# The last pass over the banded attention gets its own copy of the loop's body, and the closing stage moves into the block before it

## The diff under test

Two parts.

1. The loop over the superblocks stops one short (`Fori(0, NSB - 2)`), and superblock 7 gets its own written copy, `turn(NSB - 1, True)`, on PE, ACT, DVE and POOL, with plain numbers for `sb`, `u` and `G`. In it everything made ahead for superblock 8 is left out: the projections, their reads, rotations and carries in units 6 and 7 (`ends`), the scores, maxima, exponentials and transposes of groups past the last (`past_end`), and the copies of the next superblock's x and mask (`high_x`, `low_x`, `take_x`, `mask0`). Two waits are exchanged for ones that still come (in `turn_sums` and `add_out`). In units 6 and 7 POOL's `spread` now stands behind that unit's scatters.
2. `last_stage` is gone; its SP and DVE lists are appended to those of the second experts' block. SP waits itself for the scatters of `yt` (`put`) and then fetches. The waits between SP and DVE stay.

```diff
         def ends(sb, c):
             return isinstance(sb, int) and sb == NSB - 1 and c >= CHUNKS - 2
         def past_end(G):
             return isinstance(G, int) and G > LAST
...
 # PE, turn(sb, routed)
-                        else:
+                        elif not past_end(G + 3):
                             scores((c + 1) % CHUNKS, b - 1, u + 1, G + 3)
...
-                        transposes((b + 1) % SB_TILES, G + 1)
-                        if b == 0:
+                        if not past_end(G + 1):
+                            transposes((b + 1) % SB_TILES, G + 1)
+                        if b == 0 and not ends(sb, c):
...
                             project_q(v, vc, vsb)
...
-                            turn_sums(u)
+                            turn_sums(u, ends(sb, c))
...
             turn(0, False)
-            with pe.Fori(0, NSB - 1) as i:
+            with pe.Fori(0, NSB - 2) as i:
                 turn(i + 1, True)
+            turn(NSB - 1, True)
 # POOL
-                    unit(v, vc, vsb, spreads=True)
+                    if not ends(sb, c):
+                        unit(v, vc, vsb, spreads=True)
...
                     if routed and c == 7:
                         rt.scatter(pool, sb - 1, (2, 3))
+                    if ends(sb, c):
+                        spread(u, c)
 # second experts' block, SP
             rounds(sp, turn)
+            if result is not None:
+                for k in range(STEP):
+                    sp.wait_ge(put[k], 32 * (nth + 1) * ROUNDS)
+                fetch_outputs(sp, s, got)
+                for i in range(NSB):
+                    sp.wait_ge(summed, START + i + 1)
+                    r = slice(i * SB_TILES, (i + 1) * SB_TILES)
+                    sp.dma_start(tokens[:, r, :], s.x[:, r, :]).then_inc(s.s_out, 16)
+                sp.wait_ge(s.s_out, 16 * NSB)
 # second experts' block, DVE, at its end
+            if result is not None:
+                ch = Chain(dve, s.signals["last"]["chain"])
+                for i in range(NSB):
+                    combine(nc, ch, s, got, i, 2)
+                    dve.sem_inc(summed, 1)
```

More of the change, by code:

```diff
@@ L673, in units, with ends, past_end @@
             return u, u + 2, (c + 2) % CHUNKS, (sb if c + 2 < CHUNKS else sb + 1)
+        def ends(sb, c):
+            return isinstance(sb, int) and sb == NSB - 1 and c >= CHUNKS - 2
+        LAST = SB_TILES * CHUNKS * NSB - 1
+        def past_end(G):
+            return isinstance(G, int) and G > LAST
         ROOT, TURN, LOGITS, EXPS, COUNT = (2, 2), (3, 2), (3, 3), (4, 0), (5, 2)
@@ L745, in values, with turn_sums @@
                 ins.then_inc(S["pv"], 1)
-            def turn_sums(u):
+            def turn_sums(u, unprojected):
                 pe.wait_ge(S["rb"], START + u + 1)
-                pe.wait_ge(S["v_sb"], START + u + 3 + CHUNKS)
+                if unprojected:
+                    pe.wait_ge(S["r_sb"], START + u)
+                else:
+                    pe.wait_ge(S["v_sb"], START + u + 3 + CHUNKS)
                 for t in range(SB_TILES):
@@ L805, in turn @@
                             project_q(v, vc, vsb)
-                        if b == 1:
+                        if b == 1 and not ends(sb, c):
                             project_k(v, vc, vsb)
-                        if b == 2:
+                        if b == 2 and not ends(sb, c):
                             if vc == 0:
@@ L879, in turn @@
                             rt.exponentials(act, sb - 1)
-                        if b == 0:
+                        if b == 0 and not ends(sb, c):
                             read_q(v, vc)
-                        if b == 1:
+                        if b == 1 and not ends(sb, c):
                             read_k(v, vc)
-                        if b == 2 and c == 4:
+                        if b == 2 and c == 4 and not ends(sb, CHUNKS - 1):
                             act.wait_ge(S["k_ps"], START + CHUNKS * sb)
@@ L890, in _ @@
             turn(0, False)
-            with act.Fori(0, NSB - 1) as i:
+            with act.Fori(0, NSB - 2) as i:
                 turn(i + 1, True)
+            turn(NSB - 1, True)
         @block.vector
@@ L941, in add_out @@
                 dve.wait_ge(S["out"], START + CHUNKS * sb + 1)
-                dve.wait_ge(S["xs"], START + sb + 1)
+                if isinstance(sb, int) and sb == NSB:
+                    dve.wait_ge(S["rb"], START + CHUNKS * (NSB - 1) + 3)
+                else:
+                    dve.wait_ge(S["xs"], START + sb + 1)
                 own = s.padded[:, bass.ts(sb, SB_TILES), :]
@@ L967, in turn @@
                         G = SB_TILES * u + b
-                        if b == 1 and c == CHUNKS - 1:
+                        if b == 1 and c == CHUNKS - 1 and not ends(sb, c):
                             ch.link(nc.vector.tensor_copy(mask0[:, :], masks[:, (sb + 1) % SB_PER_BATCH, :]))
@@ L979, in turn @@
                             rt.assign(dve, sb - 1, few)
-                        maxima(c, (b + 3) % SB_TILES, G + 3)
+                        if not past_end(G + 3):
+                            maxima(c, (b + 3) % SB_TILES, G + 3)
                         if b == 0:
@@ L1096, in turn @@
                         add_bias(sb)
-                    if vc == 0:
+                    if vc == 0 and not ends(sb, c):
                         pool.wait_ge(S["v_ps"], START + CHUNKS * (sb + 1))
                         take_x(sb + 1)
-                    if c == 5:
+                    if c == 5 and not ends(sb, CHUNKS - 1):
                         low_x(sb + 1)
-                    unit(v, vc, vsb, spreads=True)
+                    if not ends(sb, c):
+                        unit(v, vc, vsb, spreads=True)
                     if routed and c == 3:
@@ L1749, in bass_hybrid @@
         full_stage(nc, m, s)
[L1750 to L1777, removed]
+        expert_stage(nc, m, 3, s, out)
 def kernel(**inputs):
```

20 lines of the change are left out of this document (14 added, 6 removed).

## The program it belongs to

```python
x = x + banded_attention(norm(x))   # 16 heads of 64, a token sees its own block of 128 and the one before
x = x + experts(norm(x))            # 8 experts of width 512, the best 2 of each token, weighted and summed
x = x + full_attention(norm(x))     # one head of 128
x = x + experts(norm(x))
```

## Where the time went without the edit

| | us |
|---|---|
| median of 3 runs | 1553.63 |
| lowest and highest run | 1550.43 and 2271.89 |
| the profiled execution, whole | 1557.52 |
| its span, first to last instruction | 1555.8 |
| banded attention, from the block's start to its end | 28 to 810.4 |
| one looped superblock | 93 to 96 |
| second experts' block | 1352.0 to 1533.5 |
| last stage | 1533.6 to 1555.8 |

### Profiler output for the unedited kernel

How to read it: one execution, slowest core, us unless ns; L and a number is a source line. 1 busy time by engine, 2 the same in 40 slices (tenths; PEclk the granted TensorE clock), 3 DMA queues, 4 the chain that set the end, 5 groups by cost and what they waited for, 6 DMA issues and landing times. The chain is left out here.

```text
span 1555.8 us, 34583 instructions
## 1 busy us (share of the span) xinstructions
PE 1285.8 (83%) x9684; PEld 1011.7 (65%) x9684; DVE 1052.4 (68%) x3673; ACT 905.6 (58%) x2301; POOL 778.7 (50%) x812
## 2 busy tenths in 40 slices
PE   3999999999999999999963888809978885288890
PEld 2677766766776666766743888805765665288890
DVE  7566877878777776877754555566886788355563
ACT  2677768777776776767642444406765664144450
POOL 3566676685866768567562444500022422435451
PEclk9899999999999999999985999959998998599996
DMA  8999990000000000000013122130000000121215
GB/s 255 210 207 207 208 167 8 4 12 1 15 0 6 10 0 15 0 7 8 0 56 108 56 60 59 45 108 1 1 14 15 25 16 16 45 58 57 62 54 162
DMA packets 129396, 91.89 MB, mean 59 GB/s; under 512 B 9115, under 2 KB 122030, under 8 KB 128992
## 3 DMA queue, kind: packets, MB, share of 16 engines
q1 hardware_dynamic: 118080, 71.84, 21.6%
q0 software_dynamic: 9248, 16.94, 3.3%
q10 hardware_dynamic: 1920, 1.60, 0.3%
HBM read 30.86 MB, written 61.64 MB: 59 GB/s over the span
## 5 line engine op out<-in xcount | busy, mean ns | idle before, releaser
L905 DVE CUSTOM_DVE_ANT_0 sc<-ps,mask 128x256 f32<-128x256 f32 x518 | 199.2, 421 | 159.4 <-PE ps L720 137.1
L827 ACT ACTIVATE sc<-sc,mx 128x256 f32<-128x256 f32 x516 | 256.9, 501 | 38.8 <-DVE mx L905 38.2
L1055 POOL TENSOR_TENSOR rot<-rot,sin 128x512 f32<-128x512 f32 x132 | 183.6, 1391 | 185.9 <-DVE rot L914 185.9
L1202 POOL DMA_INDIRECT yt<-yo,xt x160 | 160.4, 1002 | 197.9 <-DVE yo L1302 169.4
L534 POOL DMA_INDIRECT xg<-r_xw,r_slot x128 | 126.6, 989 | 170.0 <-DVE r_slot L511 137.9
L835 ACT COPY pT<-pt 128x512 f32<-128x512 f32 x257 | 150.1, 584 | 104.0 <-PE pt L730 95.7
L720 PE MATMUL ps<-K,Q 64*128 64x256 f32 x1036 | 193.3, 436 | 14.7 <-DVE mx L905 14.7
L1262 ACT ACTIVATE hT<-ph,b 128x256 f32<-128x256 f32 x320 | 125.4, 475 | 87.0 <-PE ph L1225 87.0
L730 PE MATMUL pt<-ident,sc 128*128 128x128 f32 x1028 | 170.7, 289 | 1.8 <-ACT sc L827 1.6
L743 PE MATMUL po<-pT,V 128*64 128x128 f32 x2048 | 170.7, 288 | 0.0
L730 PEld LDWEIGHTS pt<-ident,sc 128*128 128x128 f32 x1028 | 109.3, 142 | 86.6 <-issue 58.5
(11 more groups left out here) (235 smaller groups left out, 2730.3 us busy)
## 6 DMA issues: line engine op xcount, KB each, us to landing
xg<-zeros SPq DMA_DIRECT2D x76, 520.0 KB, 9.9
xt<-xg SPq DMA_DIRECT2D x80, 130.0 KB, 2.1
got<-yt SPq DMA_DIRECT2D x32, 256.0 KB, 4.4
yt<-yo,xt POOLq DMA_INDIRECT x160, 2.3
xg<-r_xw,r_slot POOLq DMA_INDIRECT x128, 2.3
w<-in_w SPq DMA_DIRECT2D x1, 2048.0 KB, 8.1
out_x<-x SPq DMA_DIRECT2D x8, 256.0 KB, 4.3
x<-in_hidden SPq DMA_DIRECT2D x6, 256.0 KB, 8.2
```

The source lines that it names most:

```text
L827: nc.scalar.activation(sc[:, b, h, :], sc[:, b, h, :], ACT.Exp, scale=-1.0, bias=mx[:, b, h:h + 1], accum_out=ls[:, c % 2, b, h:h + 1]).th ...
L905: nc.vector.tensor_tensor_reduce(sc[:, b, h, :], ps[:, h, 0:2 * P], (mask0 if b == 0 else mask)[:, :], -float(HD) ** -0.5, 3e38, ALU.add, ...
L1055: nc.gpsimd.tensor_tensor(rot[:, which, :], rot[:, which, :], s.sin[:, pos(sb)], ALU.mult).then_inc(S["pool"], 1)
L1202: nc.gpsimd.indirect_dma_start(out=s.yt, out_offset=bass.IndirectOffsetOnAxis(ap=xt[:, k, r, HID:HID + 1].bitcast(U32), axis=0), in_=yo[:, ...
```

## A guess before measuring

PE was taken to pace the superblocks, POOL's DRAIN to end the banded attention, a chain without PE to fill the last stage. Terms 1.0+2.0+4.5+7.3+6.9=21.7 us, from the median 1553.6 to 1532; range 1524 to 1541.

## Timing with the edit

Change in run time: -1.3%.

Four runs of the changed kernel have a median of 1532.93 us (1529.88 to 1534.22), beside 1553.22 for the kernel before on the same chip. The ratio, taken against 1552.80, which is the median of the kernel before without its one outlier of 2271.89, is 0.9872, with a 95% interval of 0.9849 to 0.9896, so about 19.9 us less (16 to 23). Three repeats of it in later comparisons gave 0.9858, 0.9882 and 0.9871. The prediction said 1532 and 21.7 us less.

The account below looks back on a forecast made before the run.

Parts of the forecast that it names:

- loop's edge: Jump back into the loop, where ACT idles 2.09 us: straight code for the last superblock gives -1.0 us.
- unit 6: Next to last unit of superblock 7: without its projections 11.27 us become 9.3, -2.0 us.
- unit 7, to DVE's end: Last unit of superblock 7, last scores to DVE's last addition: 13.74 us become 9.2, -4.5 us.
- POOL behind DVE: End of the banded attention: POOL's DRAIN ends 0.6 us behind DVE instead of 7.9, -7.3 us.
- fold: Kernel's end: SP fetches once the scatters land, beside POOL's 6.6 us DRAIN; -6.9 us (6.6 to 7.1).
- the rule of 12 ns: Trainium skill's claim that frame DRAINs take about 12 ns on all engines; by it the change gives 15.6 us.
- PE's own times: Best case in unit 6: groups reach PE's 1.62, 1.62, 1.71 and 3.14 us, giving -2.8 us.
- The clock: Rival: TensorE's granted clock falls already in the last two units of superblock 7, +4 us, 1536; chance 0.10.
- the fold gives nothing: Rival, kernel's end: data need POOL's 6.6 us, or POOL's queue work holds up the fetches; 1539; chance 0.05.
- code must be fetched: Rival, copied superblock: 16 code loads each stop their engine 2.1 us, 34 us in all, 1566; chance 0.03.
- POOL's DRAIN stays the end by more: Rival, banded attention's end: later scatters or a held-up spread end the block up to 4 us later, 1536; chance 0.07.
- More gain: Rival: projections worth their full time, DRAIN hidden, routing on plain numbers quicker; 1528; chance 0.10.

Follow-up runs that it names:

- the copy alone: The kernel before with superblock 7 as written code, all work ahead still made, last stage as before; 1554.49 us, ratio 0.9982.
- part 2 alone: The kernel before with only the last stage folded into the second experts' block, loop over seven superblocks kept; 1548.96 us, ratio 0.9949.
- the copy without `low_x`: The kernel before with superblock 7 as written code, only POOL's low_x left out of it, last stage as before; 1558.45 us (one run).

## Afterwards

### Why the prediction was right

The total was right, and so were the mechanisms of the big terms. That 1532 was met within 1 us is luck in part: a gain in unit 5 that wasn't counted stood against smaller gains at the loop's edge and in the fold, and against 3.1 us lost in the second experts' block. Measured in the two profiled executions, from scores to scores as the prediction counts:

| term | predicted | measured | from |
|---|---|---|---|
| loop's edge | 1.0 | 0.3 | unit 0: 11.85 to 11.55 |
| unit 2 | 0 | 0.2 | |
| unit 5 | 0 | 3.3, some 1.5 of it the clock | 15.02 to 11.72 |
| unit 6 | 2.0 | 2.1 | 11.27 to 9.18 |
| unit 7, to DVE's end | 4.5 | 4.6 | 13.74 to 9.13 |
| POOL behind DVE | 7.3 | 7.8 | 7.95 to 0.15 |
| fold | 6.9 | 6.1 | 29.2 to 23.1, from the last landing |
| second experts' block | 0 | -3.1 | 175.0 to 178.1, to the last landing |

Without the clock in unit 5 these add up to 19.8 us, beside 19.9 from the medians; the stages in between vary by 1 or 2 us as well, so that close a match is chance too.

*POOL's DRAIN* held as a rate: 4.7 us behind POOL's last instruction for 57 DMAs, 6.575 for 80, 8.54 for 104. Its end was predicted 0.6 us behind DVE's and came 0.15 ahead, because the last `spread` took 0.62 us and not the 1.07 I took, and the scatters were through at t + 3.6, not t + 4.0 (t = 774.42). The 15.6 us that the prediction gave for the rule of 12 ns is a wrong sum: it keeps the measured DRAIN in the kernel before. Without it that block would have ended with the last issue at 805.60, 3.1 us behind DVE, and the sum is 1.0 + 2.0 + 4.5 + 3.1 + 0.2 = 10.8.

*Units 6 and 7* held nearly to the tenth, but not for the reason given. The prediction put PE's own time for a group at 1.62 us and let the reading of the maxima hold it at 1.82. The maxima are read 1.71 us behind the scores, about as worked out, but PE has no idle time there (14.28 of 14.32 us busy): its own steps are 0.63 (scores), 0.58 (transposes) and 0.59 (values), 1.80 together. Only in the first two groups of unit 6 are the scores stretched, to 0.97 and 0.95 us, where DVE comes late from the slots. The 1.62 took the transposes at the 0.41 us that they have when a projection follows; followed by the values they take 0.58, also in unit 7, where no scores and no maxima stand in between. Both limits lie at 1.8 us, so the size came out right by chance, and the case of -2.8 for "PE's own times" wasn't there to be had. It also means that PE was busier than the 88% that spoke against the clock's fall.

*The loop's edge* failed in "PE feels it one group later ... 0.85". ACT's idle gap did go: its first exponential of the superblock follows without idle time, and PE's step fell from 3.36 to 2.51. But the unit's last step rose from 3.27 to 3.83. The timelines of PE and POOL in the kernel after:

```profile
705.20 1.06 PE L773 MATMUL pout<-wo,oT 128*128 128x128 f32 x8
706.72 0.66 PE L764 MATMUL pj<-ident,rb 128*128 128x128 f32 x4 [0.47 <-POOL rb L1093]
```

```profile
697.51 1.03 POOL L534 DMA_INDIRECT xg<-r_xw,r_slot  x1 [0.16 <-issue]
...
706.05 0.61 POOL L1093 COPY rb<-rs 128x512 f32<-128x512 f32 x1
```

POOL has four scatters at the edge of each superblock, ahead of the rotation and the `spread` that `turn_sums` needs. While ACT held PE up, POOL had the time; without that, POOL is late, and PE waits 0.47 us. The copy alone shows the same 2.51 and 3.83. This was the question "what is late next", not asked of this term.

*Unit 5* I hadn't counted: "I count nothing" was said of the plain numbers, and `high_x`, `low_x` and `take_x` had no price in the sum because PE doesn't execute them. From scores to scores, as in the table, unit 5 of superblock 7 takes 15.02 us in the kernel before with the clock fallen and 13.53 with part 2 alone, where it didn't fall; 12.57 in the copy, 11.53 in the copy without `low_x` and 11.72 in the kernel after. So the clock is 1.5 of the 3.3, the written code gave 1.0, the missing `low_x` 1.0, and the other omissions took back 0.2. Why the written code gives 1.0 here is open. (From `values` to `values` the last step also holds the projection of unit 6, so there the unit falls further, to 11.29.) Such cover stood in the prediction's words ("DVE's use of memory") for unit 7 only.

*The clock* took the other way than its rival said. In units 6 and 7 it stayed at 1.00, with PE busy without a gap until `turn_sums`. In unit 5 of the looped superblocks it fell in some and not in others. Windows of before (unit 5 of superblocks 7 and 6), then of after (unit 5 of superblocks 6 and 7), clock third from the end; the first three hold the looped code:

```profile
764.40:779.60 15.20, 13.78 (x95) 10.02 (x94) 11.94 (x41) 8.54 (x24) 7.05 (x8) 0.89 0.00 0
...
668.85:685.05 16.20, 14.96 (x97) 10.85 (x97) 11.62 (x42) 8.52 (x24) 8.03 (x9) 0.79 0.00 0
```

```profile
662.80:676.40 13.60, 12.37 (x97) 9.05 (x97) 11.83 (x40) 8.60 (x24) 7.07 (x8) 1.00 0.00 0
755.44:766.73 11.29, 11.29 (x93) 8.37 (x92) 10.31 (x35) 7.97 (x22) 5.86 (x5) 1.00 0.00 0
```

The same looped unit takes 13.6 us at 1.00, 15.2 at 0.89 and 16.2 at 0.79 (full is 2.4 GHz, and the level it falls to 1.2). Ahead of the fall PE waits for DVE's maxima, behind the routing of unit 5:

```profile
766.47 1.04 PE L720 MATMUL ps<-K,Q 64*128 64x256 f32 x4 [1.42 <-DVE mx L905]
```

Before had four such units of seven, part 2 alone one, the copy alone three, the kernel after one. Of the nine traces with the trimmed copy, none shows it in superblock 7, where PE is busy for the whole unit. Of the 8.4 us ahead of the changed code it explains the larger part: before had three such units there, at 16.1 to 16.3 us, and after one at 15.2, which is 6.4 us; another 2.7 us lie ahead of the loop, and what of the rest went the other way is within the steps' scatter. Both belong to these two executions and not to the change. That the trim takes away one of the seven places where the clock can fall is likely, not shown. Behind the block the clock went against the change, 3.1 us in the second experts' block; "a longer experts' block" was named as a sign of being wrong. The prediction's words on granted-clock dips that fall otherwise in the stages behind cover it, with 3 to 4 us either way, but its sum holds nothing for it.

*The fold* gave 6.1: the start of the fetches is right (0.1 us after the last landing), but the chain behind it took 23.1 us and not 22.2. The step that failed is "fetches, additions and stores are the same": 16 fetches took 11.4 to 12.0 us in the five traces with a last stage of its own, and 12.5 to 13.2 in the nine folded ones, and DVE waits 0.3 to 0.4 us for each pair of them. POOL's DRAIN isn't the cause (shown); landed scatters just before aren't either as it seems, since the 16 fetches behind the first experts' block took 12.04 right behind them and 11.5 to 12.2 a DRAIN later. What it is stays open.

Of the rivals, *the fold gives nothing* and *code must be fetched* are refuted by part 2 alone and by the copy alone. (The rows give queues; that q8 is PE's is the prediction's reading of them and isn't shown.) *POOL's DRAIN stays the end by more* didn't come: POOL ends ahead of DVE. *More gain* was partly there, in unit 5 and in the DRAIN hidden altogether, and was given back by the edge, the fetches and the second experts' block. The lower end of the range of terms, 18.4, takes POOL's term at 6.8, which no sentence gives; with the 7.3 of the text it is 18.9.

### What to carry to other kernels

Read a block's end for the engine that ends it, and count what its DRAIN costs: on POOL it goes by the indirect DMAs of the block, so their last issue belongs as early as the data allow, ahead of any wait that isn't theirs, and what needs only the data goes into the same block behind a wait for the landings. When such a wait is removed, ask who is second: twice here the next engine (POOL's spread at the edge, SP's issuing of 16 fetches) stood within a microsecond or six. And an engine with time to spare isn't free: its long instruction can hold up another engine's small ones on the critical path.

### What the runs showed of the hardware

A DRAIN of POOL costs 0.0816 us for each indirect DMA of its block, from 8 to 104 of them, whether they moved rows or none, and 18 us of waiting don't shorten it. Without any it takes 0.046 us. On the other engines a DRAIN can look long and isn't: in the tail of the kernel before DVE's lasts 4.75 us, from 828.4 to 833.2, and DVE's last instructions end at 833.2 too, so it covers what the engine still has to do. In the kernel after DVE's 0.73 us end 0.1 us behind its last addition.

In the trace of only the copy, the small DVE instructions with two inputs that start beside a 1.3 us instruction of POOL end 0.05 us behind it: L480 at 762.76, POOL's L1083 at 762.71; L482, started 0.01 us behind L1055, ends at 763.99, L1055 at 763.94. The Trainium skill ("SBUF — State Buffer", section "Who interferes with whom") states that a DVE instruction with two SBUF inputs contends with a GpSimd instruction that reads SBUF, and that the pair of ports which the two engines share is an exclusive lock; the trace agrees, with 1.15 and 1.32 us where an undisturbed one of them takes 0.18.
